# Causal mask added by VectorE inside the row maximum instead of by TensorE products

### What does this kernel compute?

```python
# first attention
scores = jnp.einsum('bhqd,bhkd->bhqk', q, k) / math.sqrt(D)
causal = jnp.tril(jnp.ones((S, S), bool))
scores = jnp.where(causal[None, None], scores, -jnp.inf)
attn = jax.nn.softmax(scores, axis=-1)
out = jnp.einsum('bhqk,bhkd->bhqd', attn, v)
# second attention
attn = jnp.einsum('bikgd,bjkd->bkgij', qg, k) * scale
attn = jnp.where(causal, attn, jnp.finfo(dt).min)
p = jax.nn.softmax(attn.astype(jnp.float32), axis=-1).astype(dt)
```

### What was edited?

The mask products of PE (lines 1259 and 1410) are removed. DVE's reduction of each score tile becomes one operation, `masked_maximum`: it reads the scores in PSUM and a mask in SBUF, writes -(score + mask) back over the scores in PSUM, and gives the minimum of what it wrote, which is the negated row maximum. `maskb` is now 128 x 512, zeros and then the old mask, so that its last (i4 + 1) x 128 columns fit each tile. In the first attention ACT's exponential reads the negated scores and undoes the sign with scale -1. In the second attention nothing reads the scores again. The loop of the first attention is written out: 38 bodies in place of 14 and a loop of eight. Three small tiles (`sums`, `negmax`, `rinv`) move to the area that the first attention gives back.

```diff
-        maskb = sb("maskb", [P, P], BF16)
+        maskb = sb("maskb", [P, S], BF16)
...
-            first = LAG + 2
-            for s in range(first):
-                body(s, s)
-            with eng.Fori(0, KV - 1) as i:
-                for c in range(8):
-                    body(i * 8 + (first + c), first + c, i)
-            for s in range(first + 8 * (KV - 1), LAST):
+            for s in range(LAST):
                 body(s, s)
...
-                                                      ACT.Exp, bias=negmax[:, kp, i4:i4 + 1],
+                                                      ACT.Exp, bias=negmax[:, kp, i4:i4 + 1], scale=-1.0,
...
+            def masked_maximum(dst, scores, i4):
+
+                return dve.tensor_tensor_reduce(out=scores, in0=scores, in1=maskb[:, S - (i4 + 1) * P:], scale=-1.0, scalar=HUGE,
+                                                op0=ALU.add, op1=ALU.min, accum_out=dst)
...
-                            op = dve.tensor_reduce(negmax[:, kp, i4:i4 + 1], wide[:, at:at + (i4 + 1) * P], AX,
-                                                   ALU.max, negate=True)
+                            op = masked_maximum(negmax[:, kp, i4:i4 + 1], wide[:, at:at + (i4 + 1) * P], i4)
...
-                            op = dve.tensor_reduce(bneg[:, Q % 2, i4, h:h + 1], small[:, at:at + (i4 + 1) * P], AX, ALU.max, negate=True)
+                            op = masked_maximum(bneg[:, Q % 2, i4, h:h + 1], small[:, at:at + (i4 + 1) * P], i4)
...
-                            pe.matmul(wide[:, at:at + (i4 + 1) * P], qT[:, st, h, i4 * P:(i4 + 1) * P],
-                                      kT[:, st, 0:(i4 + 1) * P], start=True, stop=False)
-
-                            mm = pe.matmul(wide[:, at + i4 * P:at + (i4 + 1) * P], identb[:], maskb[:], start=False,
-                                           stop=True)
+                            mm = pe.matmul(wide[:, at:at + (i4 + 1) * P], qT[:, st, h, i4 * P:(i4 + 1) * P],
+                                           kT[:, st, 0:(i4 + 1) * P], start=True, stop=True)
...
-                        mm = pe.matmul(small[:, at + i4 * P:at + (i4 + 1) * P], identb[:], maskb[:], start=False, stop=True)
...
-        "maskb": mask.astype(bf),
+        "maskb": np.concatenate([np.zeros((P, S - P), f), mask], 1).astype(bf),
```

More of the change, by code:

```diff
@@ L51 @@
 FAR = 4096.0
+HUGE = 3e38
 SCORE_AT = [2 * S - P, 2 * S, S, 0]
@@ L90, in program @@
         ln_rs = sb("ln_rs", [P, NT])
-        sums = sb("sums", [P, 2, ST])
-        negmax = sb("negmax", [P, 2, ST])
-        rinv = sb("rinv", [P, ST])
         in_a = ExitStack()
+        sums = sb("sums", [P, 2, ST], F32, in_a)
+        negmax = sb("negmax", [P, 2, ST], F32, in_a)
+        rinv = sb("rinv", [P, ST], F32, in_a)
         wo = sb("w_o", [P, H, D], F32, in_a)
@@ L1407, in query_scores @@
                         at = SCORE_AT[i4]
-                        pe.matmul(small[:, at:at + (i4 + 1) * P], bqkT[:, Q % 3, h, i4 * P:(i4 + 1) * P],
-                                  bqkT[:, Q % 3, BREP, 0:(i4 + 1) * P], start=True, stop=False)
-                        mm = pe.matmul(small[:, at + i4 * P:at + (i4 + 1) * P], identb[:], maskb[:], start=False, stop=True)
+                        mm = pe.matmul(small[:, at:at + (i4 + 1) * P], bqkT[:, Q % 3, h, i4 * P:(i4 + 1) * P],
+                                       bqkT[:, Q % 3, BREP, 0:(i4 + 1) * P], start=True, stop=True)
                     mm.then_inc(b_s, 1)
```

### What does the profiler show before the change?

The page is one execution under the profiler, slowest core; times in us unless marked ns, Lnnn a source line. Parts: engine busy times, 40 slices in busy tenths (PEclk is TensorE's granted clock), DMA queues, the critical chain, the costliest instruction groups (busy, mean ns, idle before and its releaser), DMA issues.

```text
span 870.2 us, 13115 instructions
## 1 busy us (share of the span) xinstructions
PE 724.6 (83%) x4351; PEld 455.8 (52%) x4370; DVE 565.7 (65%) x1541; ACT 322.8 (37%) x880; POOL 306.1 (35%) x364
## 2 busy tenths in 40 slices
PE   5569999999999999899998859816799997958960
PEld 3336565555566555567786434514456654534530
DVE  5768888788878888634114957355778754695544
ACT  1335555555555555433002224002466543314200
POOL 2432333333333333200002452673465422127274
PEclk9789999999999999999997969966999999878995
DMA  7000000010000000000198023230000004104243
GB/s 283 0 1 26 13 1 25 0 36 0 24 0 0 0 24 1 1 1 1 55 414 292 1 73 117 84 94 23 1 1 2 2 2 196 46 1 134 86 126 92
DMA packets 18675, 49.55 MB, mean 57 GB/s; under 512 B 4160, under 2 KB 12992, under 8 KB 18112
## 3 DMA queue, kind: packets, MB, share of 16 engines
q1 hardware_dynamic: 13728, 35.65, 11.0%
q0 software_dynamic: 4896, 13.24, 5.3%
HBM read 41.22 MB, written 7.34 MB: 56 GB/s over the span
## 4 chain that ended last, share of the span: by engine, by line
PE 33%; DVE 25%; ACT 15%; POOL 10%; issue 10%; DMA 4%; DVEq 0%; POOLq 0%; SPq 0%; ACTq 0%
PE ps L1235 6%; ACT probs L640 5%; ACT nq L624 4%; POOL xg L593 4%; POOL hrs L476 3%; DVE prod L1111 3%; PE ps L1531 3%; DVE hst L874 3%; DVE probs L930 3%; PE ps L1581 2%; PE ps L1448 2%; ACT w_down L718 2%; DVE qT L885 2%; DVE oT L940 2%; PE ps L1596 2%
## 5 line engine op out<-in xcount | busy, mean ns | idle before, releaser
L1221 PE MATMUL ps<-w_qkv_a,xnT 128*128 (+2 forms) x256 | 97.9, 511 | 11.2 <-ACT nq L624 10.5
L916 DVE TENSOR_REDUCE negmax<-ps 128x1 f32<-128x512 f32 (+3 forms) x128 | 56.9, 485 | 68.0 <-PE ps L1259 68.0
L476 POOL TENSOR_TENSOR hrs<-hve,half 128x5 f32<-128x5 f32 x32 | 38.5, 1205 | 158.9 <-DVE hneg L900 158.7
L659 ACT COPY pT<-ps 128x512 f32<-128x512 f32 (+1 forms) x96 | 43.2, 523 | 125.9 <-PE ps L1339 125.9
L1256 PE MATMUL ps<-kT,qT 128*128 128x512 f32 (+3 forms) x256 | 86.8, 461 | 1.0 <-DVE qT L885 1.0
L593 POOL DMA_INDIRECT xg<-y_rows,slot_of x64 | 64.5, 1008 | 55.5 <-DMA y_rows<-turn 36.8
L624 ACT ACTIVATE nq<-ps,hnm,hrs 128x128 f32<-128x128 f32 x160 | 59.2, 459 | 65.0 <-POOL hnm L478 65.0
L470 POOL TENSOR_TENSOR ma<-nq,rotA 128x512 f32<-128x512 f32 x32 | 53.9, 1683 | 66.5 <-ACT nq L624 66.5
L1271 PE MATMUL ps<-pT,vA 128*128 128x512 f32 (+3 forms) x256 | 75.9, 440 | 0.0
L640 ACT ACTIVATE probs<-ps,negmax 128x512 f32<-128x512 f32 (+3 forms) x128 | 66.5, 558 | 10.1 <-DVE negmax L916 10.1
L1221 PEld LDWEIGHTS ps<-w_qkv_a,xnT 128*128 128x128 f32 x256 | 46.5, 200 | 34.4 <-issue 19.9
(11 more groups left out here) (178 smaller groups left out, 1491.3 us busy)
## 6 DMA issues: line engine op xcount, KB each, us to landing
w_down<-in_w_down SPq DMA_DIRECT2D x2, 4096.0 KB, 13.7
y_rows<-turn SPq DMA_DIRECT2D x32, 128.0 KB
w_qkv_a<-in_w_qkv SPq DMA_DIRECT2D x4, 768.0 KB, 5.8
w_gate<-in_w_gate SPq DMA_DIRECT2D x4, 512.0 KB, 3.3
w_o<-in_w_o SPq DMA_DIRECT2D x1, 2048.0 KB, 12.5
xn_rows<-xn SPq DMA_DIRECT2D x2, 1024.0 KB, 10.4
x_res<-in_x SPq DMA_DIRECT2D x2, 512.0 KB, 6.2
xg<-y_rows,slot_of POOLq DMA_INDIRECT x64, 2.8
```

Of the source, the lines that this page charges most:

```text
L476: pool.tensor_tensor(hrs[:], hve[:], half[:, 0:REP + 1], ALU.pow).then_inc(head_pow, 1)
L916: op = dve.tensor_reduce(negmax[:, kp, i4:i4 + 1], wide[:, at:at + (i4 + 1) * P], AX, ALU.max, negate=True)
L1221: mm = pe.matmul(dst, xnT[:, k, col:col + P], w, start=(k == 0), stop=(k == KT - 1))
```

### How long did it take before?

| | |
|---|---|
| median of 3 runs | 871.43 us (870.56 to 871.48) |
| profiled execution | 871.96 us, its span 870.2 us |
| mean granted TensorE clock | 0.921 of full speed |
| busy: PE, DVE, ACT, POOL | 724.6, 565.7, 322.8, 306.1 us |
| chain that ended last: PE, DVE, ACT, POOL, issue, DMA | 33%, 25%, 15%, 10%, 10%, 4% |

### Faster or slower?

The kernel now needs 0.54% less time.

The changed kernel takes 867.72 us (median of 17 runs, 864.50 to 870.46) against 872.07 us of the kernel before on the same chip (17 runs, 869.84 to 877.0). The ratio is 0.9946, 95% interval 0.9933 to 0.9959: faster by 4.7 us, with 3.6 to 5.8 in the interval (the two medians alone differ by 4.35; the means by 4.7). The forecast was 871.6 us, "same", in a range from 868.0; the time lies 0.3 us outside it, on the faster side, where the rival "the read hides" had 868.4 us.

A forecast was written before the change was run, and what follows sets the result against it. Bounds: a POOL, ACT and DVE loop, then PE, in the first attention; alternating limits in the second. Terms -2.7 - 0.5 + 2.4 + 1.0 = +0.2 us gave 871.6 us, "same", range 868.0 to 882.5.

The forecast's parts named there:

- the read hides: Rival, chance 0.28: DVE's accumulator read adds 0.04 us or less per fused operation, second attention's periods shrink; 868.4 us.
- r: Time the one-column result adds to each fused DVE operation in both attentions: taken as 0.09 us, between 0 and 0.24.
- steps written out: First attention's loop: three steps at its turns fall from 11.36 to 11.18 us, -0.5 us.
- second attention: Mask products off PE's chain -0.8 and -1.2 us, against DVE's costlier fused operations on the chain and four longer periods, +1.0.
- What bounds the kernel: First attention: an 11.18 us POOL, ACT and DVE loop, PE in the last four steps; second: three alternating limits.
- The 27 operations: Fused DVE operations on the chain, mostly at the second attention's start, some in the first attention: 27 x 0.09 = +2.4 us.
- Mask products on the chain, tail of the first attention: Twelve PE mask products counted on the chain at 0.055 us each: -0.7 us.
- four longer periods: Second attention, 640 to 691 us: DVE's fused operations lengthen each 12.70 us period by 0.25 us, +1.0 us in all.
- Its other loop, over ACT, POOL and PE: Second attention's periods, 640 to 691 us: without four mask products this loop would shrink from 12.70 to 12.48 us.
- DVE becomes the bound of the second attention: Rival, chance 0.25: the read costs 0.15 us, each of four periods grows by 0.98 us; +4.8 us, 876.2 us.
- The port is lost: Rival, chance 0.08: in the first attention POOL's line 470 starts before DVE's line 860, slowing 25 steps; 882 us.
- Half rate: Rival, chance 0.07: DVE reading and writing one PSUM bank costs 1.3 us more a head in the second attention; 906 us.

The follow-up runs named there:

- e10: Against the kernel before: steps written out, fused operation and no mask products in the first attention's score steps except the last four; 870.12 us, ratio 0.9962.
- e13: Control: the kernel before, unchanged, timed against itself; ratio 1.0009.
- e1: Against the kernel before: only the first attention's steps written out, mask products and plain reductions kept; 871.3 us, ratio 0.9990.
- e7: Changed kernel plus PE products with zeros in place of the mask products in the second attention's first eight heads; 868.06 us, ratio 0.9940.
- e9: Against the kernel before: steps written out, fused operation and no mask products only in the first attention's last four score steps; 866.53 us, ratio 0.9919.
- e11: Same kernel as e4, first attention changed and second as before, timed again on the chip of e9 and e10; 867.89 us, ratio 0.9934.
- e8: The changed kernel itself, timed again on the same chip as e5, e6 and e7; 868.34 us, ratio 0.9947 to the kernel before.
- e5: Against the kernel before: steps written out, fused operation and no mask products in the second attention alone; 870.91 us, ratio 0.9976.
- e4: Changed kernel with the second attention as before, so the fused mask is in the first attention alone; 867.67 us, ratio 0.9945.
- e6: Changed kernel with mask products and plain reductions kept in the second attention's first eight heads; 869.67 us, ratio 0.9968.

### Why was the prediction wrong, step by step?

Two things went wrong, and they are not the same. The sign of the forecast hung on r, the cost of the read behind the fused operation. Most of the gain that was measured and not forecast lies in the first attention, in two terms that were too small.

| | forecast, us | by times, us | by rows, us |
|---|---|---|---|
| steps written out | -0.5 | -2.1 +- 0.9 | -0.65 |
| rest of the first attention | -0.7 + 0.5 | -2.4 +- 1.2 | -1.5 |
| second attention | -2.0 + 1.9 + 1.0 | -0.1 +- 1.1 | 0 |

**What bounds the kernel** was read rightly: the repeating step is a loop over POOL and DVE, and PE's work taken out of it was worth nothing that was measured. e10 shows it, and the period of 11.20 us.

**r, the read behind the fused operation: the step that failed.** I took 0.09 us from ACT's read, since DVE's trace had none. It is 0.043. The 27 operations then cost 1.2 us instead of 2.4, and the periods shrink instead of growing by 0.25 us each: about 3 us of the sum. The range in which I put it, 0 to 0.24, held it; the likeliest value was chosen by the nearest kind of work on another engine, when DVE's own rows, small operations every 0.07, were nearer. The sign of the forecast hung on this choice. The Trainium skill ("VectorE: DVE Perf Modes", section "Two Vector instructions with no wait between them") is right that there are two instructions: the row of 141 ns. The measurement adds that both together take only 0.043 us more of the engine's time here than a plain reduction.

**Mask products on the chain, tail of the first attention: mis-sized.** Forecast 12 x 0.055 = 0.7 us. Measured: 0.44 us for a step, so 1.3 in the three of my count, and 0.16 in the step ahead of them, 1.5 in all (at a clock of 1.00; e13 and e1 against e7, e9 and e11). It is 0.89 in the two that lie between the first output projection and the last group of it (48.68 or 48.69 us in all kernels with, 47.79 or 47.80 in all without the products there; by the two fences above 430.09 - 381.41, the start of the first output projection in e10, against 426.62 - 378.83 in e9). A piece in the chain gives what an instruction adds where it stands; it does not give what its neighbours would take without it. The pooled times give 2.4 us (870.14 to 867.75), with an error of some 1.2; e9 alone gave more, with 6 runs. Rows and times agree within that. e9's profile is one of the five without the fall of the clock in the first of these steps, and e10's is not: of the 3.1 us between the two profiles over this tail, 1.6 are that fall and 1.5 the mask products. The prediction had no term for the fall.

**Steps written out.** Forecast -0.5 from the turns, 0.65 by the rows, so right in size and place by the rows; the times say 2.1 +- 0.9. The difference is not settled.

**Second attention.** Forecast: -0.8 and -1.2 for mask products, +1.0 for four longer periods and +1.9 (21 of the 27 operations) for DVE on the chain, +0.9 in all. Measured: the periods shrank by 0.31 each, which is what the prediction's loop over DVE gives with the measured r (0.25 - 12 x 0.047 = -0.31). Its other loop, over ACT, POOL and PE, was to stop this at 12.48 us; the measured 12.39 shows that it was put too long. The head loop as a whole lost 1.8 us. The start, where I had +18 x 0.09 - 0.8, went up by 1.8 us, only 0.6 of it for DVE. The rest came with a lower granted clock (1.2 us in e8's own rows), which was in no term and in no rival. So the stage comes out at nothing (e5 against the pooled written out: +0.8 us with an error of some 1.2; e4 against the changed kernel: none). That the forecast, +0.9, is not far from this is luck: the periods shrank instead of growing, and what was lost at the start came mostly with a clock for which it had no term.

**The sum by what was measured:** -0.65 (turns) - 1.5 (tail) + 0 (second attention) = -2.2 us by rows, against -4.7 (3.6 to 5.8) by times. 1.5 us of the gap is that of the written out steps, 0.9 that of the tail, where the times have an error of 1.2. The gap is left open. A fall of the clock as in the first tail step moves one execution by 1.0 to 1.7 us, so single profiles cannot close it.

**The rivals.** "The read hides" had the right r and nearly the right time, 868.4, and that is luck in part: it took 0.9 us from the second attention's periods and 2.0 from its mask products, where the whole second attention gave nothing (e4), and it had only 1.0 us for the first, which gave the gain. "DVE becomes the bound of the second attention" came true as a place (the chain goes over line 787) and not as a loss. "The port is lost": line 860 kept its place by 0.05 us, with 0.54 us of slack before it. "Half rate": 697 against 691 ns, ruled out.

### What carries over to other kernels?

Take out only the work that stands in the chain: 16 of 256 mask products, those of the last four steps of the first attention, carry what the rows show of the products' gain. Read the price of a short product between larger ones from a stretch with it against one without, not from its own row or piece. And where a change thins out PE's work just before a stretch that PE bounds, ask for the granted clock of that stretch before counting the gain. Compare stretches only between profiles with the same clock in them: in one kernel, profiled twice (before and e13), the way to the first output projection differed by 1.7 us for that reason alone.

### What did the runs show of the hardware?

- A DVE operation that reads and writes the same PSUM bank, with a second input from SBUF and an accumulated result, runs as fast as a plain reduction for 512 elements (697 against 691 ns) and 51 ns longer for 128 (331 against 280). The read of the accumulator (141 ns) starts together with the next operation; from start to start the fused operation adds 0.043 us on average.
- A bf16 product of 128 columns between fp32 products costs PE 0.11 us, 0.055 in its own place and as much in the product behind it.
- PE's granted clock fell to its lower level at the start of the second attention in each profile in which either PE's products were fewer or DVE's work between them longer, with 1.2 us lost in e8; adding products of zeros back (e7) did not prevent it.
- In the first tail step of the first attention the granted clock fell in 13 of 18 profiles, in some executions of a kernel and not in others, and cost 1.0 to 1.7 us.
- Getting to a stage earlier need not carry through: in its profiled execution e6 reached the second router 1.65 us before e8 and left it 0.65 us after it, with the clock at 0.50 there against 0.69.
